# A top-25 neighbour gather on one core: the search moved ahead of the second chunk, and timetables of their own for the last two lists

## The chip, the cores and the metric

The kernel runs on one core of a Trainium2 chip. The metric is the time of one execution on the device in microseconds (us); lower is better. A core has five engines that run their own instruction streams and meet at semaphores: PE (TensorE, matmuls), DVE (VectorE), ACT (ScalarE), POOL (GpSimd, which here does nothing but issue gathers) and SP (which issues the plain transfers).

## The reference

For each of 8 batches of 2048 nodes, `adj` says which nodes are neighbours, and `x` holds 256 features a node. Each node takes its first 25 neighbours in order of index, the maximum of their features, a linear layer on its own features and that maximum, a ReLU, adds the result to its own features, and normalises the row.

```python
mask = A != 0
scores = jnp.where(mask, -jnp.arange(N), neg_inf)
vals, idx = jax.lax.top_k(scores, 25)          # the first 25 neighbours
feats = jnp.where(valid[..., None], X[idx], neg_inf)
agg = feats.max(axis=2)
agg = jnp.where((degree <= 25)[..., None], jnp.maximum(agg, 0.0), agg)
h = jnp.concatenate([X, agg], axis=-1)         # (8, 2048, 512)
out = jax.nn.relu(h @ W + b)                   # W is (512, 256)
return layernorm(x + out)
```

## The kernel before

**Tiles and steps.** The 8 x 2048 rows are 128 tiles of 128 nodes, 16 tiles a batch. All engines walk the same steps, one new tile a step, and each engine works in one step on several tiles of different age: `lagged(g, p, half, k)` is the tile that came in k steps ago, and the code calls it `one`, `two`, `three` and so on. Step s loads the adjacency of tile s, searches the neighbours of tile s - 2, joins the rows of tile s - 3, and stores tile s - 11. Steps 0 to 31 and the last ones are written out; those of batches 2 to 5 stand in a loop. Within a step each engine executes what its `step` function lists, in that order, and a wait holds up all that stands behind it on that engine.

**One tile.** PE transposes the adjacency (`flip`), ranks the neighbours inside groups of columns (`rank_in_group`), and so part of the neighbours is fetched by matmuls with one-hot matrices out of x in SBUF (`picks`, four chunks of 16 matmuls into two PSUM tiles `ps_pick`). For each node up to G = 10 further neighbours are left. Their numbers are found by `word_sums` on PE and a search on DVE (`top_words`, then two rounds of max with a replace between them, then three small operations that write `idx`, L824 before). POOL then gathers these 10 rows a node with 10 indirect DMAs (`gather`, L389) into one of two buffers `rows`, which ACT has filled with zeros first (`zero_rows`, after the tile before last is finished). Rows 0 to 3, 4 to 7, and 8 to 9 of a gather have a semaphore each.

**Joining on DVE.** Chunk c is the maximum of `ps_pick` and the rows so far. `first_chunk` (L610) needs gathered rows 0 to 3. `meet(three, 1)` (L603) needs rows 4 to 7, and `next_chunk(three, 1)` (L616) joins the second chunk; `meet(three, 2)` needs rows 8 and 9; `halve` and `finish` end the tile (`agg`, L638). Each frees a PSUM tile for a later `picks` of PE. `second_picks` (L586) and `picked_already` (L580) make one-hot matrices.

**Where the search stands before.** In DVE's step the search of the tile `two` is woven into the joining of the tile `three`, which is one tile older:

```python
top_words(two, 0); both = top_words(two, 1)
first_chunk(three)            # waits for rows 0 to 3
after(both); sem_inc(words_read, 1); max
met = meet(three, 1)          # waits for rows 4 to 7
match_replace
next_chunk(three, 1, met)
max; absent; clamp; idx       # then POOL may gather tile two
```

`words_read` (L799) is what PE's second `flip` of the step waits for, since it writes into the same PSUM bank.

**Lists.** A node for which this does not do (too many left over, or a degree above 25) is put on its batch's list of up to 128 nodes: `flags` and `spots` on DVE, `spot_sums` and `list_sums` on PE, `read_spots` and `read_list` on ACT every fourth step. `redo` on POOL is a branch for a list that overflows; it is not taken here. After the batch the list is worked off beside the next batch's tiles: `list_places` (L697, which nodes), `list_adj_load` on POOL (L477, 1 MB), `list_scores`, four `list_round`s with a `list_replace` between them (top 32 by max of 8, each on 2048 columns; L718, L707 writes 8 numbers), 25 `list_gather`s on POOL (L496), `list_fold`s, `list_fold_end` (L747), `list_x_load` (L486), turn, output, residual, normalise, and `list_store` (L507).

**The order.** `listed(g, p, half, lag)` gives the batch whose list has a given piece of work in this step: lag steps after the batch's last tile came in. Before, the lags are the same for all batches: places and adj 5, scores 6, rounds 7 to 13, gathers 8 to 20 with two a step, x 20, fold end 21, store 25. POOL's step is: redo, list adj, list gathers, list x, list store, then the 10 gathers of the tile. The lists of the last batch have no tiles beside them: they run from step 133 to step 153, after the last tile's gathers, which are in step 129.

Of the kernel before, what the change touches and what calls it, by code (L numbers as in the profile page):

```python
# [14 lines left out]
S = 25  # L15
MADE_FIRST = 11
MADE = 30
U = 4
# [3 lines left out]
TOP = 32  # L22
# [18 lines left out]
def build(nc: bass.Bass, x: bass.AP, adj: bass.AP, w: bass.AP, bias: bass.AP, out: bass.AP):  # L41
    B, N, C = x.shape
# [11 lines left out]
    LIST_LAST = NT + 26  # L54
# [5 lines left out]
    with ExitStack() as ctx:  # L60
# [198 lines left out]
        def listed(g, p, half, lag):  # L259

            first = (p - lag) % KB == 0
            tile = lagged(g, p, half, lag + KB) if first else None
            return tile if tile and tile.p == 0 else None

        def done(eng, sm, t, ago=0):

            if not isinstance(t, int) or t >= ago:
                eng.wait_ge(sm, t - ago + 1)

# [58 lines left out]
        def _(pool):  # L328
# [163 lines left out]
            def list_gather(of, ks):  # L492
                pool.wait_ge(list_idx_ready, TOP // 8 * of.g + ks[-1] // 8 + 1)
                pool.sem_inc(begun, 1)
                for k in ks:
                    pool.indirect_dma_start(  # L496
                        out=list_rows[:, k, :], out_offset=None, in_=x_rows,
                        in_offset=bass.IndirectOffsetOnAxis(ap=list_idx[:, k:k + 1], axis=0),
                        bounds_check=last_row, oob_is_err=False,
                    ).then_inc(list_rows_in[k // 4], 16)  # L500
# [12 lines left out]
            def step(g, p, half):  # L513
# [3 lines left out]
                of = listed(g, p, half, 5)  # L517
                if of:
                    list_adj_load(of)
                for q in range(8, 21):  # L520
                    of = listed(g, p, half, q)
                    if of:
                        list_gather(of, range(2 * (q - 8), min(2 * (q - 8) + 2, S)))
                of = listed(g, p, half, 20)
                if of:
                    list_x_load(of)
                of = listed(g, p, half, 25)
# [8 lines left out]
        def _(dve):  # L536
# [229 lines left out]
            def list_work(g, p, half):  # L766

                for q, work in ((6, list_scores), (14, list_edges), (21, list_fold_end)):
                    of = listed(g, p, half, q)
                    if of:  # L770
                        work(of)
                for q, work, r in ((7, list_round, 0), (8, list_replace, 0), (9, list_round, 1), (10, list_replace, 1),
                                   (11, list_round, 2), (12, list_replace, 2), (13, list_round, 3),
                                   (14, list_fold, 4), (16, list_fold, 8), (18, list_fold, 12), (19, list_fold, 16),
                                   (20, list_fold, 20)):
# [413 lines left out]
```

## Time and profile before

| | |
|---|---|
| median of 3 runs | 2306.28 us (2303.82 to 2307.12) |
| the profiled execution, its own time | 2302.64 us |
| its span, first to last instruction | 2301.0 us |
| mean granted TensorE clock | 0.964 |
| busy: PE, DVE, POOL, ACT | 1926.5, 1928.8, 1647.6, 1519.4 us |
| gathers of tiles on POOL (1280) | 1406.6 us |
| gathers of list rows on POOL (200) | 201.2 us |

The profiled execution is the one that the rows further down come from. The engines overlap, so the busy times do not add up; what counts is which of them the others wait for, and in which stretch.

### The profile page before, as it was taken

The page shows a single profiled execution, that of the slowest core. Times are in us where ns is not written, and L with a number is a line of the kernel's source. Part 1 is how long each engine was busy: PE and PEld are TensorE (multiplying, and loading weights), DVE is VectorE, ACT ScalarE, POOL GpSimd, SP SyncE. Part 2 cuts the span into 40 slices and gives each one's busy share as a digit, 9 for nine tenths or more (in the row PEclk, how much of TensorE's full clock was granted, in tenths as well). Part 3 has the DMA queues.
Part 4 walks back from the last instruction along what each step waited for, and adds up shares of the span by engine and source line. Part 5 has one row for each costly group of instructions (what it writes and reads, how often), then busy time and mean ns, then how long its engine had stood idle before and what let it go on. Part 6 is the DMA issues. An engine that isn't in the chain of part 4 may idle for free.

```text
span 2301.0 us, 49407 instructions
## 1 busy us (share of the span) xinstructions
PE 1926.5 (84%) x17928; PEld 1743.3 (76%) x17928; DVE 1928.8 (84%) x4402; ACT 1519.4 (66%) x1810; POOL 1647.6 (72%) x1538
## 2 busy tenths in 40 slices
PE   5788988888888888888888898888888888888861
PEld 4687877787787877787878787778778777788851
DVE  5777878997889888997889988899889998898865
ACT  5666766767676776675766676677676776767620
POOL 5666666777767777777777777677776777777744
PEclk8999999999999999999999999999999999999985
DMA  5343343444434444434444444334444444443322
GB/s 169 100 135 115 121 133 126 131 150 132 159 123 135 154 127 145 145 128 133 152 129 138 148 131 154 125 128 153 134 141 141 132 139 141 131 142 121 116 69 69
DMA packets 146541, 304.56 MB, mean 132 GB/s; under 512 B 41519, under 2 KB 99684, under 8 KB 129015
## 3 DMA queue, kind: packets, MB, share of 16 engines
q1 hardware_dynamic: 73264, 185.23, 23.5%
q0 software_dynamic: 72960, 115.52, 17.3%
q8 instruction: 148, 2.42, 0.4%
q14 instruction: 169, 1.38, 0.2%
HBM read 371.85 MB, written 17.83 MB: 169 GB/s over the span
## 4 chain that ended last, share of the span: by engine, by line
POOL 54%; issue 26%; DVE 9%; DMA 7%; POOLq 2%; PE 1%; DVEq 0%; ACT 0%; SPq 0%
POOL rows L389 47%; DMA rows<-in_x_dram,idx 6%; POOL list_rows L496 6%; DVE ps_pick L603 3%; DVE rows L616 3%; PE ps_y L1105 1%; POOLq L400 1%; POOLq L408 1%; POOLq L409 1%; PE ps_pick L1059 0%; DMA list_rows<-in_x_dram 0%; DVE idx L824 0%; DVE most_in L822 0%; DVE absent L820 0%; POOL out_dram L507 0%
## 5 line engine op out<-in xcount | busy, mean ns | idle before, releaser
L389 POOL DMA_INDIRECT rows<-in_x_dram,idx x1280 | 1406.6, 1099 | 534.4 <-issue 387.3
L1059 PE MATMUL ps_pick<-xp,pick 128*128 128x256 f32 x8192 | 1091.6, 287 | 96.6 <-DVE rows L616 93.8
L1059 PEld LDWEIGHTS ps_pick<-xp,pick 128*128 128x128 f32 x8192 | 1007.7, 191 | 114.4 <-issue 95.3
L893 ACT ACTIVATE rows<-zeros 128x2560 f32<-128x2560 f32 x128 | 299.9, 2343 | 300.4 <-DVE agg L638 300.2
L603 DVE TENSOR_TENSOR ps_pick<-ps_pick,rows 128x1024 f32<-128x1024 f32 (+1 forms) x256 | 246.3, 962 | 180.1 <-DMA rows<-in_x_dram,idx 164.9
L871 ACT CAST mask<-ps_work 128x1024 f16<-128x1024 bf16 x256 | 256.4, 1002 | 151.6 <-PE ps_work L1005 151.3
L881 ACT ACTIVATE code<-ps_work 128x512 bf16<-128x512 f32 x512 | 277.5, 595 | 118.4 <-PE ps_work L1019 118.0
L616 DVE TENSOR_TENSOR rows<-ps_pick,rows 128x1024 f32<-128x1024 f32 x256 | 309.9, 1211 | 1.2 <-issue 0.5
L1005 PE MATMUL ps_work<-ident_h,sign_sb 128*128 128x128 bf16 x2048 | 158.1, 221 | 130.8 <-DVEq L799 122.5
L496 POOL DMA_INDIRECT list_rows<-in_x_dram,list_idx x200 | 201.2, 1006 | 89.7 <-issue 89.7
L1087 PE MATMUL ps_y<-w_sb,hT 128*128 128x256 f32 x1024 | 258.0, 397 | 0.0
L886 ACT ACTIVATE pick<-code,first_bias 128x2048 fp32r<-128x2048 bf16 x128 | 256.7, 2006 | 0.2 <-PE ps_pick L1059 0.2
L863 ACT ACTIVATE sign_sb<-adj_sb 128x2048 bf16<-128x2048 uint32 x128 | 245.1, 1914 | 5.9 <-DMA adj_sb<-in_adj_dram 5.9
L1005 PEld LDWEIGHTS ps_work<-ident_h,sign_sb 128*128 128x128 bf16 x2048 | 123.0, 98 | 149.8 <-issue 148.7
L610 DVE TENSOR_TENSOR rows<-ps_pick,rows 128x1024 f32<-128x1024 f32 x128 | 155.5, 1215 | 80.3 <-DMA rows<-in_x_dram,idx 80.0
L1087 PEld LDWEIGHTS ps_y<-w_sb,hT 128*128 128x128 f32 x1024 | 194.5, 200 | 24.3
L1017 PE MATMUL ps_work<-mask,rank_in 128*128 128x512 f16 x512 | 185.5, 386 | 8.6 <-ACT mask L871 6.2
L586 DVE TENSOR_SCALAR pick<-code 128x2048 fp32r<-128x2048 bf16 x128 | 164.4, 1284 | 8.1 <-issue 5.9
L1019 PEld LDWEIGHTS ps_work<-mask,less_h 128*128 128x128 f16 x1024 | 101.2, 99 | 77.0 <-issue 4.4
L1019 PE MATMUL ps_work<-mask,less_h 128*128 128x128 f16 x1024 | 142.0, 221 | 0.0
L1036 PE MATMUL ps_found<-value_of,mask 128*128 128x125 f16 x1024 | 132.8, 223 | 10.8 <-DVE picked L580 10.8
L1038 PE MATMUL ps_found<-value_of,picked 128*128 128x125 f16 x1024 | 131.4, 220 | 0.0
(132 smaller groups left out, 2631.9 us busy)
## 6 DMA issues: line engine op xcount, KB each, us to landing
adj_sb<-in_adj_dram SPq DMA_DIRECT2D x128, 1024.0 KB
rows<-in_x_dram,idx POOLq DMA_INDIRECT x1280, 2.4
x_sb<-in_x_dram SPq DMA_DIRECT2D x128, 128.0 KB
out_dram<-res SPq DMA_DIRECT2D x128, 128.0 KB
x_piece<-in_x_dram SPq DMA_DIRECT2D x56, 256.0 KB
list_rows<-in_x_dram,list_idx POOLq DMA_INDIRECT x200, 2.8
list_rows<-in_x_dram SPq DMA_DIRECT2D x1, 2048.0 KB, 10.5
w_sb<-in_L_gnn_W_dram SPq DMA_DIRECT2D x1, 512.0 KB, 11.2
```

The source lines that it names most:

```text
L389: pool.indirect_dma_start(out=rows[:, b, k, :], out_offset=None, in_=x_rows, in_offset=bass.IndirectOffsetOnAxis(ap=idx[:, b, k:k + 1], ax ...
L496: pool.indirect_dma_start(out=list_rows[:, k, :], out_offset=None, in_=x_rows, in_offset=bass.IndirectOffsetOnAxis(ap=list_idx[:, k:k + 1] ...
L603: return free(dve.tensor_tensor(chunks[c][:, 0:k, :], chunks[c][:, 0:k, :], rows[:, three.p % 2, ROWS_OF[c].start:ROWS_OF[c].stop, :], ALU ...
L616: dve.tensor_tensor(far, chunks[c][:], far, ALU.max).then_inc(chunk_free[c], 1)
L863: act.activation(sign_sb[:], adj_sb[:].bitcast(U32), ACT.Sign, accum_out=degree[:, r:r + 1]).then_inc(sign_done, 1)
L871: act.copy(mask[:, 8 * h:8 * h + 8, :], ps_mask[h]).then_inc(mask_done[h], 1)
L881: act.activation(code[:, b, 4 * q:4 * q + 4, :], ps_group[q][:], ACT.Relu).then_inc(code_done[q], 1)
L886: act.activation(pick[0][:], code[:, two.p % 2, :, :], ACT.Relu, bias=first_bias[:, 0:1]).then_inc(pick_done[0], 1)
L893: act.activation(rows[:, two.p % 2, :, :].rearrange("p k c -> p (k c)"), zeros[:].broadcast_to((P, G * C)), ACT.Copy).then_inc(zeroed, 1)
L1005: last = pe.transpose(ps_mask[h][:, k, :], sign_sb[:, c * P:(c + 1) * P], ident_h[:])
L1059: last = pe.matmul(ps_pick[c % 2][:, o, :], pick[q][:, k, :], xp[:, three.half, k, part, :], start=(k == blocks[0] and part == 0), stop=(k ...
L1087: last = pe.matmul(ps_y[:], hT[:, c, :], w_sb[:, c, :], start=False, stop=(c == 2 * KC - 1))
```

## The change

1. **Search.** In DVE's step `words_read`, the maxima, the replace and `idx` come ahead of `meet(three, 1)` and `next_chunk(three, 1)`. Only `first_chunk` still stands ahead of them.
2. **Timetables.** `listed(lag)` becomes `due(work)`, with the lags in a table `LIST_AT`. For batches 0 to 5 the lags are those of before. The list of batch 6 (`soon`) gets three gathers a step and ends three steps earlier; the list of batch 7 (`late`) starts at lag 2, with eight gathers a step, a round and a replace in one step, and the store at lag 13.
3. **The last four tiles.** So that the last list can start at lag 2, `flags`, `spots`, `spot_sums`, `list_sums` and `read_list` of the last group of four tiles (`final`) come one or two steps earlier.

```diff
-    LIST_LAST = NT + 26
+    LIST_AT = {"places": 5, "adj": 5, "scores": 6, "edges": 14, "x": 20, "fold end": 21, "turn": 21, "columns": 21,
+               "output": 22, "residual": 22, "deviation": 23, "scales": 24, "normalise": 24, "store": 25}
...
+    LIST_AT.update({f"gather {k}": 8 + k // 2 for k in range(S)})
+    soon = {"x": 16, "fold end": 18, "turn": 18, "columns": 18, "output": 19, "residual": 19, "deviation": 20,
+            "scales": 21, "normalise": 21, "store": 22}
+    soon.update({f"fold {4 * k}": 13 + k for k in range(1, 6)} | {f"gather {k}": 8 + k // 3 for k in range(S)})
+    late = {"places": 2, "adj": 2, "scores": 3, "edges": 6, "x": 6, "fold end": 11, "turn": 11, "columns": 11,
+            "output": 12, "residual": 12, "deviation": 12, "scales": 13, "normalise": 13, "store": 13}
+    late.update({f"round {r}": 3 + r for r in range(TOP // 8)} | {f"replace {r}": 3 + r for r in range(3)})
+    late.update({f"fold {4 * k}": 6 + k for k in range(1, 6)} | {f"gather {k}": 3 + k // 8 for k in range(S)})
+    LIST_ENDS = {B - 2: LIST_AT | soon, B - 1: LIST_AT | late}
+    LIST_LAST = NT + 14
...
+        def due(g, p, half, work):
+            lag = LIST_AT[work]
+            if (p - lag) % KB == 0:
+                tile = lagged(g, p, half, lag + KB)
+                if tile and not (isinstance(tile.g, int) and tile.g in LIST_ENDS):
+                    return tile
+            if isinstance(g, int):
+                for b, at in LIST_ENDS.items():
+                    if KB * g + p == KB * (b + 1) + at[work]:
+                        return Tile(b, 0, b % 2, KB * b)
+            return None
...
+                if six and final(six):
+                    spots(six)
                 if two:
                     done(dve, words_sum, two.t)
                     top_words(two, 0)
                     both = top_words(two, 1)
-                if three:
-                    first_chunk(three)
                 if two:
                     after(both)
                     dve.sem_inc(words_read, 1)
                     first = free(dve.max(out=most_in[:, 0:8], in_=most[:]))
                 if three:
-                    met = meet(three, 1)
+                    first_chunk(three)
                 if two:
                     after(first)
...
-                if three:
-                    next_chunk(three, 1, met)
...
+                if three:
+                    next_chunk(three, 1, meet(three, 1))
+                five = lagged(g, p, half, 5)
+                if five and final(five):
+                    flags(five)
+                of = due(g, p, half, "places")
+                if of and last_list(of):
+                    list_places(of)
                 list_work(g, p, half)
```

On DVE in the middle of an ordinary step (one of batch 0, without list work) the rows stand thus before, from the words of one tile (`ps_found`, `ps_work`) to the third chunk's meeting (L603 on 512 columns):

```order
L592 MAX most<-ps_work 128x8
L610 TENSOR_TENSOR rows<-ps_pick,rows 128x1024
L800 MAX most_in<-most 128x8
L603 TENSOR_TENSOR ps_pick<-ps_pick,rows 128x1024
L805 MATCH_REPLACE most_left<-most_in,most 128x16
L616 TENSOR_TENSOR rows<-ps_pick,rows 128x1024
L813 MAX most_in<-most_left 128x8
L820 TENSOR_SCALAR absent,n_absent<-most_in 128x10
L822 TENSOR_SCALAR most_in<-most_in,node_end 128x10
L824 SCALAR_TENSOR_TENSOR idx<-absent,most_in 128x10
L603 TENSOR_TENSOR ps_pick<-ps_pick,rows 128x512
```

And after the change at the same place (line numbers are those of the changed kernel: L637 is `first_chunk`, L630 `meet`, L643 `next_chunk`, L853 writes `idx`):

```order
L619 MAX most<-ps_work 128x8
L831 MAX most_in<-most 128x8
L637 TENSOR_TENSOR rows<-ps_pick,rows 128x1024
L836 MATCH_REPLACE most_left<-most_in,most 128x16
L842 MAX most_in<-most_left 128x8
L849 TENSOR_SCALAR absent,n_absent<-most_in 128x10
L851 TENSOR_SCALAR most_in<-most_in,node_end 128x10
L853 SCALAR_TENSOR_TENSOR idx<-absent,most_in 128x10
L630 TENSOR_TENSOR ps_pick<-ps_pick,rows 128x1024
L643 TENSOR_TENSOR rows<-ps_pick,rows 128x1024
L630 TENSOR_TENSOR ps_pick<-ps_pick,rows 128x512
```

The meeting with rows 4 to 7 and the join of the second chunk have moved from ahead of `idx` to behind it; the number of instructions is the same.

On POOL, from the last four tiles' branch of `redo` to the end of the program, the rows before are (L408 and L409 are the branch that is taken, L406 its end; `list_rows` here are the last rows of batch 6 and then all of batch 7):

```order
L408 ISA
L409 ISA
L406 UNCONDITIONAL_BRANCH
L496 DMA list_rows<-in_x_dram,list_idx 128x256 x3
L486 DMA list_x<-in_x_dram,list_row 128x256
L477 DMA list_adj<-in_adj_dram,list_row 128x2048
L496 DMA list_rows<-in_x_dram,list_idx 128x256 x4
L507 DMA out_dram<-list_z,list_row 16384x256
L496 DMA list_rows<-in_x_dram,list_idx 128x256 x21
L486 DMA list_x<-in_x_dram,list_row 128x256
L507 DMA out_dram<-list_z,list_row 16384x256
```

After the change the same stretch is this; the adj load of the last list (L505) stands ahead of that branch now, right behind the last tile's gathers:

```order
L436 ISA
L437 ISA
L434 UNCONDITIONAL_BRANCH
L523 DMA list_rows<-in_x_dram,list_idx 128x256 x25
L514 DMA list_x<-in_x_dram,list_row 128x256
L534 DMA out_dram<-list_z,list_row 16384x256 x2
```

Five gathers and the x load of batch 6 have moved ahead of the last tile's gathers, the adj load ahead of the branch, and batch 6's store behind batch 7's gathers.

## Rows read from the trace of the kernel before

**Rows 1.** The page: the chain that ended last, by engine.

```profile
POOL 54%; issue 26%; DVE 9%; DMA 7%; POOLq 2%; PE 1%; DVEq 0%; ACT 0%; SPq 0%
```

**Rows 2.** The page's groups: busy us, mean ns of one, idle before.

```profile
L389 POOL DMA_INDIRECT rows<-in_x_dram,idx x1280 | 1406.6, 1099 | 534.4 <-issue 387.3
```

**Rows 3.** Timeline of POOL, a step without and one with list gathers.

```profile
163.81 1.00 POOL L389 DMA_INDIRECT rows<-in_x_dram,idx  x1 [2.83 <-DVE idx L824]
...
1291.68 0.99 POOL L496 DMA_INDIRECT list_rows<-in_x_dram,list_idx  x1 [0.30 <-issue]
1293.04 1.00 POOL L389 DMA_INDIRECT rows<-in_x_dram,idx  x1 [0.37 <-issue]
```

**Rows 4.** Timeline of DVE, 156 to 163 us: start, duration, [idle before].

```profile
156.12 1.20 DVE L610 TENSOR_TENSOR rows<-ps_pick,rows 128x1024 f32<-128x1024 f32 x1
...
159.78 1.23 DVE L603 TENSOR_TENSOR ps_pick<-ps_pick,rows 128x1024 f32<-128x1024 f32 x1 [2.37 <-DMA rows<-in_x_dram,idx]
...
162.81 0.17 DVE L824 SCALAR_TENSOR_TENSOR idx<-absent,most_in 128x10 int32<-128x10 f32 x1
```

**Rows 5.** Waits from 65 to 406 us: us in total, times, longest.

```profile
POOL rows L389 <- DVE idx L824: 62.3, 19, 4.7
...
DVE ps_pick L603 <- DMA rows<-in_x_dram,idx: 45.8, 20, 3.9
...
PE ps_work L1005 <- DVEq L799: 20.3, 13, 3.3
```

**Rows 6.** Waits from 406 to 2195 us.

```profile
POOL rows L389 <- DVE idx L824: 67.9, 29, 5.1
```

**Rows 7.** Windows: us, busy of PE, PEld, DVE, ACT, POOL, clock, DMA.

```profile
64.68:281.73 217.05, 186.79 (x1749) 168.69 (x1748) 167.54 (x389) 146.12 (x168) 140.10 (x131) 0.96 0.37 121
...
405.47:2194.74 1789.27, 1556.78 (x14684) 1415.21 (x14683) 1567.65 (x3599) 1237.00 (x1474) 1343.19 (x1237) 0.98 0.43 137
```

**Rows 8.** Windows of three steps after a batch's end, 1173.50 to 1225.09 us, their sum.

```profile
sum 51.59, PE 45.04 PEld 40.94 DVE 47.85 ACT 34.87 POOL 36.25; mean PE 15.01 PEld 13.65 DVE 15.95 ACT 11.62 POOL 12.08
```

**Rows 9.** Timeline of PE, 166 to 182 us, a step without list work.

```profile
166.02 2.11 PE L1059 MATMUL ps_pick<-xp,pick 128*128 128x256 f32 x16 [0.90 <-DVE rows L616]
...
173.51 0.61 PE L1005 MATMUL ps_work<-ident_h,sign_sb 128*128 128x128 bf16 x8 [1.20 <-DVEq L799]
...
180.00 4.29 PE L1059 MATMUL ps_pick<-xp,pick 128*128 128x256 f32 x32
```

**Rows 10.** The end: timeline of POOL from 2207 us.

```profile
2207.36 1.00 POOL L389 DMA_INDIRECT rows<-in_x_dram,idx  x1 [0.30 <-issue]
...
2230.72 0.99 POOL L477 DMA_INDIRECT list_adj<-in_adj_dram,list_row  x1 [2.77 <-DVE list_row L697]
...
2247.89 1.00 POOL L496 DMA_INDIRECT list_rows<-in_x_dram,list_idx  x1 [16.18 <-issue]
...
2282.40 1.00 POOL L486 DMA_INDIRECT list_x<-in_x_dram,list_row  x1 [0.30 <-issue]
```

**Rows 11.** The end: timeline of DVE from 2207 us.

```profile
2207.27 1.23 DVE L603 TENSOR_TENSOR ps_pick<-ps_pick,rows 128x1024 f32<-128x1024 f32 x1 [4.66 <-DMA rows<-in_x_dram,idx]
...
2215.83 0.43 DVE L638 TENSOR_TENSOR agg<-ps_pick,rows 128x256 f32<-128x256 f32 x1
...
2229.57 0.22 DVE L697 SCALAR_TENSOR_TENSOR list_row<-list_sum,list_base,unlisted 128x1 int32<-128x1 f32 x1
...
2236.00 2.29 DVE L713 SCALAR_TENSOR_TENSOR list_adj<-list_adj,place 128x2048 f32<-128x2048 int32 x1 [0.76 <-DMA list_adj<-in_adj_dram,list_row]
...
2243.48 2.29 DVE L718 MAX8 list_top<-list_adj 128x8 f32<-128x2048 f32 x1
...
2246.20 0.23 DVE L707 SCALAR_TENSOR_TENSOR list_idx<-list_fill,node_end,list_top 128x8 int32<-128x8 f32 x1
```

**Rows 12.** Groups of DVE by shape; busy us, mean ns.

```profile
L586 DVE TENSOR_SCALAR pick<-code 128x2048 fp32r<-128x2048 bf16 x128 | 164.4, 1284 | 8.1 <-issue 5.9
...
L580 DVE TENSOR_SCALAR picked<-code 128x2048 f16<-128x2048 bf16 x128 | 87.1, 681 | 5.1 <-ACT code L881 4.9 <-DVE bias_parts L572 0.2
```

More of the change, by code:

```diff
@@ L268, in done, with final, last_list @@
                 eng.wait_ge(sm, t - ago + 1)
+        def final(tile):
+            return isinstance(tile.t, int) and tile.t == NT - U
+        def last_list(of):
+            return isinstance(of.g, int) and of.g == B - 1
         def fours(tile):
@@ L842, in step @@
                     moments(nine)
-                of = listed(g, p, half, 22)
+                of = due(g, p, half, "residual")
                 if of:
@@ L963, in step @@
                     read_spots(six)
-                if eight and eight.p % U == 0:
+                if six and final(six):
+                    read_list(six)
+                if eight and eight.p % U == 0 and not final(eight):
                     read_list(eight)
@@ L1128, in step @@
                 one, two, three, six, seven, eight, nine = (lagged(g, p, half, k) for k in (1, 2, 3, 6, 7, 8, 9))
+                if six and final(six):
+                    spot_sums(six, two)
                 if three:
                     picks(three, 0)
+                if six and final(six):
+                    list_sums(six, two)
                 if two:
@@ L1133, in step @@
                     word_sums(two, seven if seven and seven.p % U == 0 else None,
-                              after_list if after_list and after_list.p % U == 0 else None, listed(g, p, half, 22))
+                              after_list if after_list and after_list.p % U == 0 else None, due(g, p, half, "output"))
                 if one:
@@ L1140, in step @@
                     flip(one, 1)
-                if six and six.p % U == 0:
+                if six and six.p % U == 0 and not final(six):
                     spot_sums(six, two)
-                if eight and eight.p % U == 0:
+                if eight and eight.p % U == 0 and not final(eight):
                     list_sums(eight, two)
                 if nine:
-                    output(nine, listed(g, p, half, 23))
+                    output(nine, due(g, p, half, "deviation"))
                 if one:
@@ L1156, in step @@
                     turn_h(eight, one)
-                of = listed(g, p, half, 22)
+                of = due(g, p, half, "output")
                 if of:
```

69 lines of the change are left out of this document (35 added, 34 removed).

## The prediction

> **What bounds the kernel now.** I read the chain that ended last first. POOL holds 54% of it and "issue" on POOL's account much of the rest [rows 1]. So the question is what POOL waits for between its gathers. The group of the tiles' gathers has 534.4 us of idle time ahead of it [rows 2]. Back to back, two gathers stand 0.30 us apart [rows 3]; 1280 of these gaps are about 390 us, so some 144 us is real waiting, about 10 of it before the first gather. The timeline shows two kinds of step. Without list gathers POOL stands 2.83 us before the first gather of a tile, and what ends the wait is `idx` of DVE. With two list gathers in between it stands 0.37 us: they fill the hole [rows 3]. Then DVE's timeline: it starts `first_chunk` at 156.12, stands 2.37 us until rows 4 to 7 have landed, meets and joins them, and only then finishes `idx`, 162.98 us [rows 4]. That closes a loop: a tile's first eight gathers, their landing, two joins, the search, the next tile's gathers. In the first 21 steps, which have hardly any list gathers, the loop sets the pace: 16.70 us a step [rows 7], with POOL waiting 62.3 us in 19 of them and DVE 45.8 us for rows [rows 5]. From 406 us on the mean is 1789.27 / 105 = 17.04 us a step [rows 7]; POOL waits there for `idx` only 29 times, 67.9 us together [rows 6], since list gathers keep it busy otherwise.
>
> At the end, the last list has the core to itself: its adj load starts at 2230.72 and its first gather at 2247.89, 22 and 40 us after the last tile's gathers ended (2208.36, [rows 10]).
>
> **The search, part by part.** Nothing is added or removed on DVE; the meeting and the join of the second chunk (1.23 and 1.2 us) change places with the small operations. In the step of [rows 4] `idx` then comes at 156.12 + 1.2 for the first chunk + about 1.2 for six small dependent operations, so about 158.5, which is 4.3 us earlier (2.4 us of waiting and some 2.4 of joins less, 0.5 us more because small operations no longer hide behind large ones). POOL was through with its previous gather at 160.98 (2.83 us before 163.81), so it would not wait at all: `idx` has left that loop. `words_read` also comes earlier, and PE waited for it 20.3 us in these steps [rows 5].
>
> What is late next? In steps without list gathers, POOL would need only 16.70 - 2.97 = 13.7 us (62.3 / 19 - 0.31 = 2.97). PE needs more: from one first chunk to the next it took 166.02 to 181.97 (half of the double group at 180.00, [rows 9]), 15.95 us, of which 1.20 was the wait for `words_read` that goes: 14.75 us. At the clock of 0.98 that the bulk of the kernel was granted [rows 7] that is 15.05. So a step falls from 16.70 to 15.05, not to 13.7. **21 steps at 1.65 us: -34 us** (bounds: 0 if another wait takes its place; 21 x 2.97 = 62 if POOL alone bounds).
>
> In the rest, the waits for `idx` are 67.9 - 29 x 0.31 = 59 us. The better part of them lies in the three steps after a batch's end that have no list gathers (adj load, scores, output of the list before). Such three steps took 51.59 us, where POOL needs 36.25 busy and 32 gaps, 46.1; but DVE is busy 47.85 of them [rows 8], and also waits there for the list's output. So DVE bounds them, and POOL gains only the lead by which `idx` is ahead: 4.3 us once a batch, 6 batches, 26 us. Of the other 33 us, which are single late steps, a lead of 4 us should take some; I take 10. **-36 us** (bounds 0 and 59). In steps with two list gathers POOL itself is the bound (0.37 us, [rows 3]), and there the change can win next to nothing.
>
> The second chunk's join comes later against `first_chunk` by the search, about 1.2 us; where DVE waits for rows 4 to 7 anyway (2.37 us, [rows 4]) the search lies in that wait and costs nothing. If that cover is gone, it costs at most the 0.5 us of lost overlap on DVE, which is within the bounds above.
>
> **The timetables.** Batch 6's last five list gathers and its x load go ahead of the last tile's gathers: six operations of 1.31 us each (from one start to the next, 1293.04 - 1291.68 = 1.36, less the 0.06 of extra wait, [rows 3]). They delay the last tile by **+7.8 us**. Call the end of the last tile's gathers Z (before 2208.36).
>
> Before, the span ended 2301.0 - 2208.36 = 92.6 us after Z. After: rows 4 to 7 are met at 2207.27, Z - 1.1, and joined by Z + 1.5; `list_places` comes right behind, since `list_read` has moved to the step's start: Z + 1.9. The adj load starts 0.9 later (2229.79 to 2230.72) at Z + 2.8 and has landed at Z + 8.1 (2236.00 less 2230.72 is 5.3). Meanwhile DVE finishes the last tile: before at 2216.26, Z + 7.9 [rows 11]; now also `list_places` and the fold end of batch 6, about 2.4 us: Z + 10.3. So DVE, not the load, is late next. Scores 2.3 and two small operations: Z + 12.9. First round, 2243.48 to 2246.43, 2.95 us: Z + 15.8. POOL starts 1.46 us after that (2246.43 to 2247.89): Z + 17.2. The branch of `redo` is now between the adj load and these gathers and has 13 us to be done. Then 25 gathers at 1.31 bring the x load to Z + 49.9, if rounds 2 to 4 keep up. The second must be there before Z + 27: replace 2.3, the residual of one tile and that of batch 6's list (with the wait for PE's output, some 5 us together), scale, round 2.8, so Z + 26.2; narrow, so up to 4 us are in doubt. From the start of the x load to the end it took 2301.0 - 2282.40 = 18.6 [rows 10], and what follows is unchanged. End: Z + 68.5 in place of Z + 92.6, **-24.1 us** (between -20 and -26).
>
> **Sum.** -34 - 36 + 7.8 - 24.1 = -86.3. Against the profiled execution's own 2302.64 (1.64 above its span) that is 2216.3. The median of the runs is 3.6 above that execution, so I put the median after at **2220 us**.
>
> **A rule against it.** The gathers last 1.099 us in the mean, where an undisturbed one takes 1.00 [rows 2, 3]: 124 us too long in all. DVE's two one-hot operations hold 164.4 and 87.1 us [rows 12]. The Trainium skill, page "Advanced Engine Details and Errata", section "VectorE Performance Modes", says that "The second Vector SBUF port is shared with GPSIMD", so that POOL's instructions and DVE's in a two-port mode hold each other up. The trace agrees that gathers are lengthened (1.099 against 1.00 us); that a POOL without pauses is held up more, no run here shows yet. By that rule the sum would end at rival 4, by the rows alone at 2220.
>
> **The rivals.**
> 1. *Nothing from the search.* The gathers also wait for zeros of ACT, and for POOL's own sequencer; if one of these came as late as `idx` did, only the end would gain: 2306.3 - 16.3 = 2290. Against it: the wait at 163.81 is put down to `idx` alone.
> 2. *DVE and PE take over.* DVE was busy 1567.65 of 1789.27 us, 14.9 of 17.04 a step [rows 7], and the two wait for each other through two PSUM tiles. If their loop is as long as the old one nearly everywhere, the search gives some 25 us: 2265.
> 3. *POOL alone bounds.* All its waits go: -62 - 59 - 16.3, 2169. For it: DVE's waits for rows (45.8 us in 20 steps) would leave it room. Against it: PE's 14.75 us.
> 4. *Slower: longer gathers.* Every gather stands in the loop then, so what DVE's one-hot operations hold up comes straight off. They held POOL up for at most 124 us of their 251.5 us. Could they hold it up all the time, that is +127, and 2220 + 127 = 2347. It decides from 86 us on, a mean gather of 1.166 us. Against it: in a step the two run late in one tile's gathers or in the next one's, not in POOL's pause, so they met gathers before already.
>
> **How the numbers follow.** My forecast, 2190 to 2250, has 50%. Rival 2 has 20%, rival 3 has 14%, rival 1 has 9%, rival 4 has 5%, and 2% are for mishaps in the new timetable. Rivals 2 and 3 lie within 2165 to 2275; rival 1 and most of rival 4 lie outside, and this I give as the range. Faster by over 0.2% (4.6 us, about what a measurement of this kernel can tell from no change): 94%; within it 2%; slower 4%.
>
> **What would show it.** Right: the wait ahead of a tile's first gather falls from 2.83 to 0.3 us where there are no list gathers; steps there are near 15 us, and PE no longer waits for `words_read`; three steps after a batch's end stay near 47 us; the last list's first gather starts 17 us after Z and the end comes at Z + 68. Wrong: waits for `idx` or zeros that remain (rivals 1, 2), steps of 13.7 us (rival 3), or a mean gather well above 1.1 us (rival 4).

## The result and the profile after

The changed kernel takes **2216.99 us** (median of four runs, 2213.05 to 2221.55), the kernel before 2305.05 on the same chip: a ratio of 0.962, 95% interval 0.960 to 0.964. The forecast was 2220. The profiled execution took 2221.55, its span is 2219.9 us.

The page of the changed kernel: its chain that ended last, and the group of the tiles' gathers.

```profile
POOL 31%; DVE 31%; issue 20%; PE 9%; DMA 5%; POOLq 2%; ACT 1%; DVEq 0%; SPq 0%; ACTq 0%
...
L417 POOL DMA_INDIRECT rows<-in_x_dram,idx x1280 | 1409.0, 1101 | 441.7 <-issue 386.5
```

Against [rows 1, 2] the idle time ahead of a tile's gathers fell from 534.4 to 441.7 us, and the chain now spends as much time on DVE as on POOL: no engine has the loop to itself any more. The gathers themselves are no shorter, 1.101 us in the mean.

POOL's timeline in two steps of the changed kernel. The first two rows are the start of two tiles one step apart, the last one the sixth tile of a batch, right after a step with a list's output (the tiles' first gathers):

```profile
173.97 1.00 POOL L417 DMA_INDIRECT rows<-in_x_dram,idx  x1 [0.30 <-issue]
...
187.82 1.00 POOL L417 DMA_INDIRECT rows<-in_x_dram,idx  x1 [0.50 <-issue]
...
1147.34 1.00 POOL L417 DMA_INDIRECT rows<-in_x_dram,idx  x1 [3.21 <-DVE idx L853]
```

The wait of 2.83 us [rows 3] is 0.3 to 0.5, and the step 13.85 us; but one place a batch still waits for `idx`. DVE's timeline around `idx` of the changed kernel shows the new order:

```profile
169.89 1.23 DVE L637 TENSOR_TENSOR rows<-ps_pick,rows 128x1024 f32<-128x1024 f32 x1
...
171.86 0.17 DVE L853 SCALAR_TENSOR_TENSOR idx<-absent,most_in 128x10 int32<-128x10 f32 x1
173.96 1.23 DVE L630 TENSOR_TENSOR ps_pick<-ps_pick,rows 128x1024 f32<-128x1024 f32 x1 [1.93 <-DMA rows<-in_x_dram,idx]
```

The operation that writes `idx` starts 2.0 us after `first_chunk`, where it was 6.7 [rows 4], and the wait for rows 4 to 7 (1.93 us) now stands behind it. The windows of the changed kernel (columns as in rows 7) are 13 steps of the first stretch and the 105 steps from tile 22 on, as there:

```profile
59.41:246.55 187.14, 176.14 (x1739) 161.00 (x1738) 169.75 (x388) 146.04 (x168) 142.53 (x130) 1.00 0.44 140
357.62:2135.67 1778.05, 1563.23 (x14677) 1415.77 (x14674) 1587.84 (x3597) 1237.95 (x1476) 1366.21 (x1242) 0.99 0.43 138
```

187.14 / 13 = 14.40 us a step against 16.70, and 1778.05 / 105 = 16.93 against 17.04. Of the 59 us by which the first gather of tile 127 comes earlier (2194.74 to 2135.67), 48 lie in the first 22 tiles. The waits of the changed kernel in the second stretch (us in total, times, longest):

```profile
PE ps_pick L1098 <- DVE rows L643: 107.0, 105, 2.7
...
PE ps_work L1044 <- DVEq L830: 43.6, 66, 3.2
...
POOL rows L417 <- DVE idx L853: 32.7, 30, 6.8
```

POOL's wait for `idx` is halved [rows 6]. On PE the wait for `words_read` fell from 99.4 us (87 times) to 43.6, and the wait for the second chunk's join, which now stands later in DVE's step, grew from 72.2 us (67 times) to 107.0, once a step. The end of the changed kernel, on POOL, DVE and PE (the last tile's gathers end at Z = 2149.06; L1163 is `list_sums`):

```profile
2152.75 1.01 POOL L505 DMA_INDIRECT list_adj<-in_adj_dram,list_row  x1 [3.70 <-DVE list_row L724]
...
2166.47 1.00 POOL L523 DMA_INDIRECT list_rows<-in_x_dram,list_idx  x1 [12.70 <-DVE list_idx L734]
...
2199.62 1.03 POOL L514 DMA_INDIRECT list_x<-in_x_dram,list_row  x1 [0.30 <-issue]
...
2212.49 1.00 POOL L534 DMA_INDIRECT out_dram<-list_z,list_row  x1 [10.49 <-ACT list_z L986]
```

```profile
2148.88 1.23 DVE L630 TENSOR_TENSOR ps_pick<-ps_pick,rows 128x1024 f32<-128x1024 f32 x1 [1.52 <-PE ps_pick L1098]
...
2151.54 0.22 DVE L724 SCALAR_TENSOR_TENSOR list_row<-list_sum,list_base,unlisted 128x1 int32<-128x1 f32 x1
...
2160.31 2.29 DVE L740 SCALAR_TENSOR_TENSOR list_adj<-list_adj,place 128x2048 f32<-128x2048 int32 x1
...
2165.35 0.23 DVE L734 SCALAR_TENSOR_TENSOR list_idx<-list_fill,node_end,list_top 128x8 int32<-128x8 f32 x1
```

```profile
2146.02 0.25 PE L1163 MATMUL ps_found<-row_id,spot_of 128*128 128x1 f16 x4 [3.06 <-DVE spot_of L715]
2146.14 2.71 PE L1098 MATMUL ps_pick<-xp,pick 128*128 128x256 f32 x16
```

From Z to the span's end it is 70.9 us, where it was 92.7.

### The profile page after: what moved, and what is told of

Same layout as the page of the kernel before. It is cut to its first block, busy times and chain, and to the rows that moved or that the text cites. A ratio compares the mean times of both kernels' runs of the same rounds, so it can differ in the third digit from the quotient of the medians.

```text
span 2219.9 us, 49502 instructions
## 1 busy us (share of the span) xinstructions
PE 1918.4 (86%) x17928; PEld 1735.0 (78%) x17928; DVE 1953.4 (88%) x4402; ACT 1518.3 (68%) x1810; POOL 1666.2 (75%) x1538
## 3 DMA queue, kind: packets, MB, share of 16 engines
q0 software_dynamic: 72960, 115.52, 17.7%
## 4 chain that ended last, share of the span: by engine, by line
POOL 31%; DVE 31%; issue 20%; PE 9%; DMA 5%; POOLq 2%; ACT 1%; DVEq 0%; SPq 0%; ACTq 0%
POOL rows L417 25%; POOL list_rows L523 5%; DMA rows<-in_x_dram,idx 5%; PE ps_pick L1098 4%; DVE ps_pick L630 4%; DVE rows L643 3%; DVE rows L637 3%; DVE most L619 3%; DVE pick L613 3%; DVE list_top L745 2%; DVE ps_pick L657 1%; DVE rows L656 1%; DVE list_adj L753 1%; PE ps_y L1126 1%; DVE ps_pick L663 1%
## 5 line engine op out<-in xcount | busy, mean ns | idle before, releaser
L417 POOL DMA_INDIRECT rows<-in_x_dram,idx x1280 | 1409.0, 1101 | 441.7 <-issue 386.5
L630 DVE TENSOR_TENSOR ps_pick<-ps_pick,rows 128x1024 f32<-128x1024 f32 (+1 forms) x256 | 246.2, 962 | 93.7 <-DMA rows<-in_x_dram,idx 85.7
L643 DVE TENSOR_TENSOR rows<-ps_pick,rows 128x1024 f32<-128x1024 f32 x256 | 312.2, 1220 | 14.4 <-DVE ps_pick L630 0.5
L908 ACT CAST mask<-ps_work 128x1024 f16<-128x1024 bf16 x256 | 256.4, 1002 | 72.2 <-PE ps_work L1044 71.8
L523 POOL DMA_INDIRECT list_rows<-in_x_dram,list_idx x200 | 212.5, 1062 | 81.7 <-issue 64.8
L1126 PE MATMUL ps_y<-w_sb,hT 128*128 128x256 f32 x1024 | 247.0, 384 | 0.0
L1126 PEld LDWEIGHTS ps_y<-w_sb,hT 128*128 128x128 f32 x1024 | 187.7, 193 | 21.9
L637 DVE TENSOR_TENSOR rows<-ps_pick,rows 128x1024 f32<-128x1024 f32 x128 | 156.8, 1225 | 50.3 <-DMA rows<-in_x_dram,idx 49.4
```

Of the source, the lines that this page charges most:

```text
L417: pool.indirect_dma_start(out=rows[:, b, k, :], out_offset=None, in_=x_rows, in_offset=bass.IndirectOffsetOnAxis(ap=idx[:, b, k:k + 1], ax ...
L523: pool.indirect_dma_start(out=list_rows[:, k, :], out_offset=None, in_=x_rows, in_offset=bass.IndirectOffsetOnAxis(ap=list_idx[:, k:k + 1] ...
L630: return free(dve.tensor_tensor(chunks[c][:, 0:k, :], chunks[c][:, 0:k, :], rows[:, three.p % 2, ROWS_OF[c].start:ROWS_OF[c].stop, :], ALU ...
L643: dve.tensor_tensor(far, chunks[c][:], far, ALU.max).then_inc(chunk_free[c], 1)
L908: act.copy(mask[:, 8 * h:8 * h + 8, :], ps_mask[h]).then_inc(mask_done[h], 1)
L1126: last = pe.matmul(ps_y[:], hT[:, c, :], w_sb[:, c, :], start=False, stop=(c == 2 * KC - 1))
```

## The experiments

**The parts by themselves.** Three kernels: the new search with the old timetables; the new timetables with the old search; and, of the search, only that `words_read` and the first max go ahead of `first_chunk`. The first is the kernel before with this move:

```
-                if three:
-                    first_chunk(three)
                 if two:
                     after(both)
                     dve.sem_inc(words_read, 1)
                     first = free(dve.max(...))
                 if three:
-                    met = meet(three, 1)
+                    first_chunk(three)
 ...                                        (behind idx:)
+                if three:
+                    next_chunk(three, 1, meet(three, 1))
```

The second is the changed kernel with that move undone; the third leaves the second chunk's meeting and join where they were before, and moves only `first_chunk`.

> The kernel before with the search moved on DVE and nothing else. Theory (the gain came from POOL no longer waiting for idx, and it adds up with the timetables): the waits ahead of the tiles' gathers shrink by the 86 us by which they shrank with both edits, about 17 us are lost again to longer gathers, and the stretch after the last tile's gathers stays at 92 us. That is 2305 - 69 = 2236 us. Rival (the timetables are what shortened the run, the search moves the waiting elsewhere): 2285 to 2305.

> The changed kernel with the search put back behind the second chunk on DVE; the new timetables stay. Theory: six operations of POOL more ahead of the last tile's gathers, +7.8 us, and a stretch after them of 71 in place of 92.6 us: 2305 + 8 - 22 = 2291 us. In the steps with three list gathers POOL should be the bound at about 17.9 us a step. Rival (the timetables need the early search, since idx comes late in the steps with three gathers): no gain, 2300 to 2310.

> The kernel before, where only the release of the words (words_read) and the first maximum move ahead of the first chunk; idx still comes behind the second chunk. It tells apart what in the early search pays. Theory (idx itself was in POOL's loop; PE's wait for the words had slack): POOL's loop is as long as before, 2298 to 2305 us, and PE's wait for words_read is nearly gone all the same. Rival (PE's wait for the words was what held the loop): most of the 48 us of the first 21 steps comes, 2260 us or less.

Measured: search only 2230.7 us, ratio 0.968 (0.964 to 0.971); timetables only 2299.86, 0.9965 (0.995 to 0.998); words only 2296.39, 0.995 (0.993 to 0.997). Search alone gives 3.2% of the 3.8%, more than four fifths of the gain. In its trace Z comes at 2136.81 instead of 2208.36, 71.6 us earlier; the tail is as before (91.0). With the timetables alone the tail falls to 70.7 us as expected, but Z moves from 2208.36 to 2226.19. From tile 118, where the third list gather a step begins, to Z it took 173.9 us against 164.4: 9.5 more, near the 7.8. The other 8 us had come by then, 7 of them by tile 96, where both kernels have the same order of work. Part of that may be scatter between executions: in the medians the timetables gain 8.8 us (2308.64 to 2299.86), in the two profiled executions only 4.1, and the runs of the kernel before spread over 20 us. Why it is not the 14 us that were expected is open. This kernel also speaks against the granted clock as what sets the steps of the first stretch: it was 0.98 there against 0.96 before [rows 7], and a step took 216.86 / 13 = 16.68 us against 16.70 all the same.

```profile
65.14:282.00 216.86, 182.04 (x1747) 163.97 (x1745) 167.16 (x389) 145.33 (x167) 139.37 (x131) 0.98 0.38 121
```

With words only, PE's wait for `words_read` falls from 115.5 (95 times) to 49.4 us (75), and POOL's wait for `idx` stays at 123.6 us (130.2 before, both from tile 2 on). So PE's wait was at most a small part, 12 us where the whole search brings 78: what counts is that `idx` leaves the loop through rows 4 to 7.

**Earlier still.** `first_chunk` behind `idx` too:

```
                 if two:
 ...
                     dve.scalar_tensor_tensor(out=idx[...], ...).then_inc(idx_ready, 1)
+                if three:
+                    first_chunk(three)
                 if three:
                     next_chunk(three, 1, meet(three, 1))
```

> The changed kernel with the whole search ahead of the first chunk too, so that idx waits for no gathered row at all. Theory: where list gathers keep POOL busy idx already has 3 to 7 us in hand, so nothing changes there; in the steps where DVE bounds (the first 21, and the three after a batch's end) POOL gets a lead of some 2 us more, once a batch, but DVE has the same work: 2217 less 0 to 12 us, 2205 to 2217. Rival (the first chunk comes later by the 1.2 us of the search, and PE's third group of picks waits for it): 2220 to 2240.

Measured: 2221.61 us, 0.964 (0.961 to 0.967), no difference from the changed kernel. POOL's waits fall by some 8 us, but its gathers grow from 1.101 to 1.106 us. The lead of `idx` is long enough.

**What lengthens the gathers.** In the trace after, a gather that begins during certain DVE operations runs over its 1.00 us. Two kernels add work right behind each fold of a list, on DVE: the fold again (two inputs in SBUF), or a max (one input).

```
                 free(dve.tensor_tensor(list_rows[:, 0:4, :], list_rows[:, 0:4, :], list_rows[:, k:k + 4, :], ALU.max))
+                after(n)
+                free(dve.tensor_tensor(...))        (the same once more)   or   free(dve.max(out=spare[:], in_=list_rows[:, 0:4, :]))
```

A third cuts the second one-hot into two halves with the sums and maxima of the words between them:

```
-                dve.tensor_scalar(pick[1][:], code[:, three.p % 2, :, :], ...).then_inc(pick_done[1], 1)
+                free(dve.tensor_scalar(pick[1][:, 0:8, :], code[:, three.p % 2, 0:8, :], ...))
 ...                                        (ahead of first_chunk:)
+                dve.tensor_scalar(pick[1][:, 8:16, :], code[:, three.p % 2, 8:16, :], ...).then_inc(pick_done[1], 1)
```

> The changed kernel with each of the 40 list folds done twice (a maximum, so the result is the same); a fold reads two SBUF inputs on DVE for 1.22 us. Theory (a gather that starts during such an operation is held until it ends): nearly every added fold holds up one more operation of POOL by some 0.6 to 0.9 us, so the 200 list gathers and the x loads together grow from 219 to some 240 us, a mean list gather from 1.062 to about 1.15 us, and the run gets 20 to 35 us longer, 2237 to 2252. Rival (list gathers grew for another reason, such as the DMA rings being fuller): the mean list gather stays at 1.06 us, and only DVE's added 49 us count where it bounds, 2217 to 2230.

> The control to the doubled folds: the changed kernel with, behind each of the 40 folds, a maximum of 8 over the same 1024 columns into a small spare tile, about 1.2 us of DVE as well, but with a single SBUF input. Theory of the shared port: DVE is as much longer as with the doubled folds, but the mean list gather stays near 1.06 us and the run at 2217 to 2230. Rival (any busy DVE, or later list work, is what lengthens gathers): the mean list gather grows as with the doubled folds, to 1.15 us, and the run gets as long.

> The changed kernel with DVE's one-hot operation on 2048 columns (1.26 us, it lengthened 126 gathers by 83 us together) cut into two on 1024 columns, the second behind the search of the words. Theory (a gather that starts during it is held until it ends, so the loss grows with the square of its length): two halves of about 0.66 us cost about 0.33 us a tile in place of 0.65, the mean gather falls from 1.101 to about 1.075 us, and where POOL bounds (105 steps) that is 25 to 34 us: 2185 to 2195, less what the additional instruction costs DVE. Rival (the gather is held for a fixed time whenever it meets such an operation): twice as many meetings, the mean gather goes to 1.13 us or more, and the run to 2225 or more.

Measured: fold twice 2224.88 us, 0.963; fold and max 2227.46, 0.964; split 2193.6, 0.950 (0.948 to 0.953). With the fold twice it came out as its rival said: a list gather took 1.051 us, not more than in the changed kernel (1.062), and with the max 1.040. Both lost 10 us at the end only, where the folds stand alone. Since the two do not differ, they tell nothing on the cause: a gather held by the first fold is under way when the second begins, which holds no such gather (see below), and the next one starts when the added operation is nearly over. The split did as expected: the mean gather is 1.070.

**The list's output later.** The wait at 1147.34 follows a step in which DVE turns a list's output between `picked_already` and the last joins. Here `list_output` on PE goes behind the last picks (`picks(three, 3)`), and `list_residual` on DVE behind `finish`:

```
-                of = due(g, p, half, "residual")
-                if of:
-                    list_residual(of)
 ...
                 if three:
                     finish(three, halve(three))
+                of = due(g, p, half, "residual")
+                if of:
+                    list_residual(of)
```

> The changed kernel with the list's output on PE behind the fourth group of picks, and its residual on DVE behind the end of the tile, so that the tile does not wait for the list's output in the step after a batch's end. Theory (of the waits for idx that remain, the longest, 3 to 7 us before the sixth tile of each batch, come from this stop of DVE): they shrink by 2 to 3.5 us in each of six batches, 2217 - 12 to 20: 2197 to 2205. Rival (DVE's own work in these three steps bounds, the stop is covered): 2213 to 2220.

Measured: 2211.09 us, 0.9575 (0.955 to 0.960), between what was expected and its rival. POOL's waits in steps without list work, from tile 22 on, fall from 23.3 to 12.4 us in sum, and Z from 2149.06 to 2141.86. With the search only, where the output stands as in the changed kernel, that sum is 18.8 us, so a part of the fall may be scatter.

**One instruction, its form, and its length.** The second one-hot in four quarters back to back; and in one piece, with a sum along the row that nobody reads, which gives another form of the instruction.

```
-                dve.tensor_scalar(pick[1][:], code[:, three.p % 2, :, :], CODE - 1.0, None, ALU.is_equal)
+                for q in range(4):
+                    last = dve.tensor_scalar(pick[1][:, 4 * q:4 * q + 4, :], code[:, three.p % 2, 4 * q:4 * q + 4, :], ...)
 ...                                        (or)
+                dve.tensor_scalar(pick[1][:], code[:, three.p % 2, :, :], CODE - 1.0, None,
+                                  ALU.is_equal, ALU.add, accum_out=spare[:])
```

> The second one-hot is written in four quarters, one right behind the other, at the place where the changed kernel writes it in one. In the changed kernel 70 gathers of the first six groups of rows start during the one-hot (1.26 us) and run 54 us over their 1.00 us in sum; with two halves that stand apart, 27 us were left, and the mean gather was 1.070 us instead of 1.101. Theory (a gather that starts during such an instruction of VectorE is held until that one instruction ends, and the hold is let go between two instructions): each quarter is about 0.36 to 0.40 us, the overrun by the one-hot falls to about 15 to 30 us, the mean gather to 1.06 to 1.08, and the time to 2185 to 2205, ratio 0.950 to 0.957, though the quarters stand together. Rival (what holds is the stretch of VectorE as a whole, and the halves helped only because other work stood between them): the overrun stays near 54 us, the mean gather at 1.10, the time at 2217 to 2225, ratio 0.962.

> The second one-hot is written with a sum along its row besides (into a spare column, never read), in one instruction; the question is only what gathers do that start during it. Theory (it is the fast form of the one-hot, 0.6 ns an element, that holds GpSimd's instruction): if the instruction now runs at about one element a cycle (some 2.1 us, as the one-input form of 0.68 us for the other one-hot shows that there are faster and slower forms), gathers that start during it are no longer held, the overrun put to it falls from 54 us to under 10, and the mean gather to about 1.06; VectorE has 0.9 us more in each of 128 steps, so the time is 2200 to 2270, which tells nothing. Rival (any long instruction of VectorE holds): the overrun put to it grows with its length, to 80 us or more, and the mean gather to 1.12 or more. If the instruction still takes 1.26 us, the run says nothing on this.

Measured: quarters 2195.9 us, 0.952 (0.948 to 0.956), mean gather 1.051; the other form 2255.63, 0.977 (0.973 to 0.981), mean gather 1.038. The groups of the one-hot and of the gathers, first with quarters, then in the other form:

```profile
L417 POOL DMA_INDIRECT rows<-in_x_dram,idx x1280 | 1345.9, 1051 | 465.4 <-issue 388.1
...
L614 DVE TENSOR_SCALAR pick<-code 128x512 fp32r<-128x512 bf16 x512 | 193.6, 439 | 8.0 <-issue 5.8
```

```profile
L418 POOL DMA_INDIRECT rows<-in_x_dram,idx x1280 | 1329.0, 1038 | 517.2 <-issue 381.9
...
L614 DVE TENSOR_SCALAR_CACHE_REDUCE pick<-code 128x2048 fp32r<-128x2048 bf16 x128 | 292.2, 2283 | 8.1 <-issue 5.7
```

The instruction is now 2.28 us long instead of 1.26, and the gathers are shorter. Of the gathers, 210 begin during it, and none of these lasts over 1.01 us. The timelines of DVE and POOL of that kernel show one that begins just ahead of it and one that begins during it:

```profile
174.01 2.29 DVE L614 TENSOR_SCALAR_CACHE_REDUCE pick<-code 128x2048 fp32r<-128x2048 bf16 x1
```

```profile
173.99 1.00 POOL L418 DMA_INDIRECT rows<-in_x_dram,idx  x1 [0.30 <-issue]
175.29 0.99 POOL L418 DMA_INDIRECT rows<-in_x_dram,idx  x1 [0.30 <-issue]
```

So it is the form, not the length: the rival falls. The time is worse all the same, since DVE has 1.0 us more in each step and POOL waits for `idx` again.

How a hold runs is seen in the changed kernel, on DVE and POOL:

```profile
122.67 1.23 DVE L613 TENSOR_SCALAR pick<-code 128x2048 fp32r<-128x2048 bf16 x1
...
196.99 1.23 DVE L613 TENSOR_SCALAR pick<-code 128x2048 fp32r<-128x2048 bf16 x1
```

```profile
122.34 1.68 POOL L417 DMA_INDIRECT rows<-in_x_dram,idx  x1 [0.30 <-issue]
...
197.07 2.03 POOL L417 DMA_INDIRECT rows<-in_x_dram,idx  x1 [0.30 <-issue]
```

A gather that starts during the one-hot ends 0.87 us after it (196.99 + 1.23 = 198.22; 197.07 + 2.03 = 199.10); over all gathers held so it is 0.86 to 0.92. A gather that was under way when the one-hot began, and would have ended during it, can be held until 0.12 us after it (123.90; 124.02), but not every one is. Of 141 such gathers of the changed kernel, the 72 in whose first 0.56 us the one-hot began were held, and the 69 that were further on were not. The list's folds and scores hold by the first rule alone: of 30 gathers under way when one of these began, and due to end during it, none was held. These two rules account for 139.7 of the 141.5 us by which the 1480 gathers of rows and of list rows overrun 1.00 us each; the rest is one gather (0.24) and overruns under 0.05. Put to the operation that holds, worked out from the rows of every gather and of DVE (us in sum; "list" is folds and scores):

| kernel | second one-hot | picked one-hot | list | all |
|---|---|---|---|---|
| before | 79.7 | 25.2 | 17.7 | 127.8 |
| changed | 83.0 | 29.3 | 25.4 | 141.5 |
| two halves | 43.5 | 30.5 | 27.7 | 102.3 |
| quarters | 20.2 | 29.9 | 23.3 | 73.0 |
| other form | 0 | 29.3 | 24.1 | 54.3 |

The quarters stand back to back, so a hold ends with its one instruction.

**Put together.** Halves and the later output; and on top of that the picked one-hot and the folds in halves and the scores in quarters.

```
+                free(dve.tensor_scalar(picked[:, 0:8, :], code[:, one.p % 2, 0:8, :], ...))
 ...                                        (behind moments:)
+                dve.tensor_scalar(picked[:, 8:16, :], code[:, one.p % 2, 8:16, :], ...).then_inc(picked_done, 1)
 ...                                        (in list_fold:)
+                for c in (0, 2):
+                    free(dve.tensor_tensor(list_rows[:, c:c + 2, :], list_rows[:, c:c + 2, :],
+                                           list_rows[:, k + c:k + c + 2, :], ALU.max))
 ...                                        (in list_scores:)
+                for c in range(0, N, N // 4):
+                    free(dve.scalar_tensor_tensor(out=scores[:, c:c + N // 4], ...))
```

> The two edits that helped alone, together: the second one-hot in two halves that stand apart (2193.6 us, ratio 0.9503) and the lists' output columns and residual behind the third picks and the finish (2211.1, ratio 0.9575; the changed kernel's own ratio was 0.962). If the two gains are of different places (held gathers; GpSimd's wait for row numbers ahead of the fifth tile of a batch), they add up: about 12 us and 4 to 10 us less, 2180 to 2190, ratio 0.944 to 0.949. If GpSimd bounds either way and the lists' wait is only passed on, 2190 to 2196 as with the halves alone, ratio 0.950.

> On top of the last kernel (2183.4 us, ratio 0.946; gathers that start during the picked one-hot of 0.68 us overrun by 24 us in sum there, those in the folds of 1.22 us by 17 us, those in the list's scores of 2.28 us by 9 us), these three are cut as well: the picked one-hot into two halves with the moments between them, each fold into two halves one right behind the other, the scores into four quarters. Theory (a hold lasts to the end of the one instruction): these overruns halve or better, 24 to 12, 17 to 8, 9 to 3, in sum about 25 us less of GpSimd's time; VectorE pays some 0.07 us a cut, 13 us over the kernel, which it can pay where GpSimd is the bound. The time falls by 0 to 12 us more, to 2171 to 2184, ratio 0.941 to 0.946. Rival (what is left of overruns falls where GpSimd waits anyway, or VectorE's 13 us tell): 2184 to 2195, ratio 0.946 to 0.951, with the overruns halved all the same.

Measured: 2183.39 us, 0.946 (0.942 to 0.950), which is what the sum of the two gains gives, while the halves alone (0.950) lie at the interval's edge; and **2174.61 us, 0.944 (0.941 to 0.946)**, five runs. The second is the fastest, but its step over the first lies within their intervals. In its trace the picked one-hot holds 7.8 us instead of 28.9 and the list 11.8 instead of 28.4, but the subtraction `over`, with two inputs in SBUF, holds 11.1 instead of 2.2.

## Why the prediction was right, point by point

- **What bounds, and the loop it closes: right.** Search alone moved Z by -71.6 us where -34 and -36 were forecast; words alone left the loop closed and gained about 12. Rivals 1 (nothing from the search) and 2 (some 25 us) have fallen. That the two terms' sum fits so well is luck: the parts were -48 and -24.
- **First steps, -34: too small, -48.** Tile 22 starts at 357.62 instead of 405.47. The step fell to 14.40 us, not to 15.05. The floor of 14.75 was one step of PE, less a single wait, raised by the bulk's 0.98. The row below is the window of that step in the kernel before: its granted clock was 1.00 already, so the raise to 15.05 had no ground. (The second half of the double group began at 182.17, not 181.97, so the step was also read 0.2 us short.) In the changed kernel the clock is 1.00 over the whole stretch (0.96 before, [rows 7]) and PE is busy 176.14 / 13 = 13.55 us a step (before 186.79 / 13 = 14.37), so the floor also held waits of PE that could shrink. The first seven steps ran at 13.8 to 14.1 us, as fast as ten gathers allow (rival 3's mechanism). PE's wait for `words_read` went from 20.3 to 3.1 us here, as forecast, but not in the rest.

```profile
166.02:181.97 15.95, 14.34 (x137) 13.11 (x137) 13.21 (x36) 10.96 (x13) 10.13 (x10) 1.00 0.37 118
```

- **The rest, -36: right as a wait, not as time.** POOL's waits from tile 22 to Z (gaps beyond 0.305 us) fell from 69.5 to 33.4 us, -36.1, in the changed kernel, and to 26.6, -42.9, with the search alone. But there that stretch is shorter by 23.8 us only, since POOL's instructions in it overrun 1.00 us by 126.9 in place of 108.1: -42.9 + 18.8 = -24.1.
- **Longer gathers, taken at nothing: +18.7 us over the whole kernel.** The gathers of rows overrun by 141.5 us in place of 127.8 and the eight x loads of the lists take 1.624 us each in place of 1.000, 5.0 us in all. Between tile 22 and Z it is 16.8 us. This is rival 4's mechanism at a seventh of its bound (127). Its "against" held: the one-hot held gathers before already (79.7 us, now 83.0). What grew most were the list's operations (17.7 to 25.4), which the rival did not name.
- **Three steps after a batch's end "near 47": 49.** From tile 67 to tile 70 it took 1163.69 - 1114.68 = 49.0 us, against 51.6 [rows 8], 18.1 of them in the step that ends with the wait of 3.21 us. DVE's stop for the list's output in the step before delays the last joins and the search; with that output moved later, the waits in steps without list work came to half.
- **Timetables, +7.8: about right**, if one counts from where they begin. From tile 118 to Z it is 170.93 us against 164.1 with the search alone: +6.8. Over the whole, Z stands 12.3 us later than with the search alone; 2.5 of it in the wait ahead of tile 117 (5.4 against 2.9). The other 3 are less than two executions of one kernel differ: the runs of either spread over some 9 us.
- **The end, -24.1: -21.8.** Steps by Z: `list_row` at +2.7 (forecast 1.9), the adj load +3.7 (2.8), DVE done with the last tile +11.1 (10.3), first round +16.5 (15.8), first list gather +17.4 (17.2), x load +50.6 (49.9). The 0.8 us at the start is PE's: the second chunk of the last tile is met at 2148.88, 1.5 us after its wait for the second picks began, and on PE `list_sums` (L1163) now stands ahead of them and waited 3.06 us for `spot_of` of DVE. That PE could be late there was not considered. The second round was in time, so the narrow place held. The rest is mostly behind the last store: its instruction ended 6.4 us before the span's end, before it was 5.0 (2295.02 + 1.03 to 2301.0). What runs that long is a drain with which POOL ends the program, 7.43 us in the changed kernel and 5.66 before; every kernel with the new timetables has the 6.4, every one with the old ones the 5.0. Why the drain grew is open. The two rows, before and after:

```profile
L60 POOLq DRAIN  x1: 5662/5662/5662, 2294.8 to 2294.8; - x1
L73 POOLq DRAIN  x1: 7432/7432/7432, 2212.3 to 2212.3; - x1
```

So the sum in spans is -71.6 + 12.3 - 21.8 = -81.1 where -86.3 stood: the first term was 14 us too small, the other terms together 19 too favourable. That the total lay within 4 us of the median is luck in part: two errors of 14 and 19 us had opposite signs.

The rule against the change was worth weighing. The Trainium skill, page "SBUF — State Buffer", section "SBUF: two separate sides", calls the port pair that VectorE and GpSimd share an exclusive lock, which a VectorE operation in a 2-port mode, or with two SBUF inputs against a GpSimd operation that reads SBUF, or a GpSimd operation takes for its whole instruction if it starts first. The same page of the Trainium skill, section "A bandwidth-pool intuition that's wrong (but worth ruling out)", has the other engine blocked until about 115 ns after VectorE's end. The traces agree on who holds, since the form without the fast mode held no gather in 128 instructions and the folds and scores did hold some, and on one of the two ends (0.12 us). They differ in that a gather which starts during such an operation needs 0.87 us more after it, and in that a gather that had started first was held all the same (122.34).

## What to carry to other kernels

When the wait that closes a loop is removed, count what takes its place: here 18.8 of the 42.9 us of waits that went from tile 22 on came back as longer gathers on GpSimd. Find that price by the start of each DMA instruction against VectorE's running one, instruction by instruction, then cut a long fast-mode VectorE instruction into pieces; four pieces back to back cost 0.5 us a step on VectorE and still gained as much as two halves set apart. And read a floor from an engine's busy time at the clock of the window from which it is read, not from a step in which it still waits.

## What the runs showed of the hardware that was not expected

The same one-hot takes 1.26 us and holds gathers, or 2.28 us and holds none, by its form alone. A held gather of 1.00 us ends either 0.12 us after the one-hot that held it, if the one-hot began in its first 0.56 us, or 0.87 us after the instruction during which it started; the one shown took 2.03 us. Folds and scores held only gathers that started during them. The list's scores (2.29 us, two inputs in SBUF) held seven gathers, by up to 1.9 us each. Joins with one input in PSUM, 0.4 to 1.2 us long and far more frequent, held nothing.
